# Moving two of nine row sums of a softmax from ScalarE's accumulator to GpSimd, and a flush add from VectorE to ScalarE and GpSimd

### Which function is being tuned?

```python
q = jnp.einsum('dc,bcn->bnd', Wq, xf) + bq
k = jnp.einsum('dc,bcn->bdn', Wk, xf) + bk[:, None]
v = jnp.einsum('dc,bcn->bdn', Wv, xf) + bv[:, None]
attn = jnp.einsum('bnd,bdm->bnm', q, k)
attn = jax.nn.softmax(attn, axis=-2)
out = jnp.einsum('bcm,bnm->bcn', v, attn)
return out.reshape(B, C, H, W) + x
```

### Which lines change?

ScalarE's exponents of chunks 0 and 1 lose their accumulator. GpSimd adds these two kept chunks up instead: for each tile four halving additions bring both from 1024 to 64 columns, and for each group five more halvings and one last addition bring them to one column, written to `ssum`. All flushes but the last are copied out of PSUM by ScalarE and added to `x_sb` by GpSimd; the last one stays on VectorE.

```diff
+    FOLDED = 2
+    FOLDS = (BANK, BANK // 2, BANK // 4, BANK // 8)
+    TAIL_FOLDS = (32, 16, 8, 4, 2)
...
 # TensorE, reuse of a flush's buffer
-                        pe.wait_ge(flush_added, count(r - BUFFERS, "flush"))
+                        pe.wait_ge(flush_copied, count(r - BUFFERS, "flush"))
...
 # ScalarE
+            def copy_flush(r):
+                i = SLOTS[r][1]
+                act.wait_ge(flush_mm, i + 1)
+                if i >= 2:
+                    act.wait_ge(flush_in_x, i - 1)
+                nc.scalar.activation(flushed[:, i % 2, :], buffer(r)[:, 0, 0:EXTRA], ACT.Copy).then_inc(flush_copied, 1)
...
                 if kind == "flush":
+                    if t < NF - 1:
+                        copy_flush(r)
                     continue
...
+                        act.wait_ge(own_folded, len(FOLDS) * (t - P_RING) + 1)
...
-                nc.scalar.activation(to, scores, ACT.Exp, bias=negm[:, s, n, j:j + 1],
-                                     accum_out=ssum[:, s, n, j:j + 1]).then_inc(t_exp, 1)
+                if j < FOLDED:
+                    nc.scalar.activation(to, scores, ACT.Exp, bias=negm[:, s, n, j:j + 1]).then_inc(t_exp, 1)
+                else:
+                    nc.scalar.activation(to, scores, ACT.Exp, bias=negm[:, s, n, j:j + 1],
+                                         accum_out=ssum[:, s, n, j:j + 1]).then_inc(t_exp, 1)
...
 # VectorE
+                dve.wait_ge(tail_folded, (len(TAIL_FOLDS) + 1) * NG)   (last_inverse)
...
-                    dve.wait_ge(flush_mm, t + 1)
-                    if t:
-                        dve.wait_ge(flush_added, t)
+                    if t < NF - 1:
+                        continue
...
 # GpSimd
+            def fold(t):
+                n = t - GROUPS[GROUP_OF[t]].start
+                pool.wait_ge(t_exp, t * NJ + FOLDED)
...
+                source = p1(t)[:, 0:FOLDED, :]
+                for k, width in enumerate(FOLDS):
+                    if k:
+                        pool.wait_ge(own_folded, len(FOLDS) * t + k)
+                    to = tails[:, n, :, :] if width == FOLDS[-1] else folded[:, :, 0:width]
+                    nc.gpsimd.tensor_tensor(to, source[:, :, 0:width], source[:, :, width:2 * width], ALU.add)\
+                        .then_inc(own_folded, 1)
+                    source = folded[:, :, :]
+            def fold_tails(i):
+                n, s = len(GROUPS[i]), i % 2
...
+                for k, width in enumerate(TAIL_FOLDS):
...
+                    nc.gpsimd.tensor_tensor(tails[:, 0:n, :, 0:width], tails[:, 0:n, :, 0:width],
+                                            tails[:, 0:n, :, width:2 * width], ALU.add).then_inc(tail_folded, 1)
...
+                nc.gpsimd.tensor_tensor(ssum[:, s, 0:n, 0:FOLDED], tails[:, 0:n, :, 0], tails[:, 0:n, :, 1], ALU.add)\
+                    .then_inc(tail_folded, 1)
             def scale_sums(i):
...
+                pool.wait_ge(tail_folded, (len(TAIL_FOLDS) + 1) * (i + 1))
...
+            def add_flush(i):
+                pool.wait_ge(flush_copied, i + 1)
...
+                nc.gpsimd.tensor_tensor(xs, flushed[:, i % 2, :], xs, ALU.add).then_inc(flush_in_x, 1)
...
                     scale_sums(i - 1)
                     weigh_v(i - 1)
+                fold(t)
                 (copy of the odd columns of chunk 2, as before)
+                if t == GROUPS[i].stop - 1:
+                    fold_tails(i)
+                if t in FLUSH_AT:
+                    add_flush(FLUSH_AT[t])
```

More of the change, by code:

```diff
@@ L114, in attention_kernel @@
     BUFFERS = 3
+    FOLDED = 2
+    FOLDS = (BANK, BANK // 2, BANK // 4, BANK // 8)
+    TAIL_FOLDS = (32, 16, 8, 4, 2)
+    assert 2 * FOLDS[0] == JW and FOLDS[-1] == 2 * TAIL_FOLDS[0] and FOLDED < OWN_CHUNKS
     GT1 = 4
@@ L220, in attention_kernel @@
             weight = sb("weight", [128, GT1, OWN_CHUNKS], F32, l1)
+            folded = sb("folded", [128, FOLDED, BANK], F32, l1)
+            tails = sb("tails", [128, GT1, FOLDED, BANK // 8], F32, l1)
+            flushed = sb("flushed", [128, 2, EXTRA], F32, l1)
         ps = ctx.enter_context(nc.psum_tensor("ps", [128, 8, BANK], F32))
@@ L245, in attention_kernel @@
         extra_kept, fill_mm, flush_mm, flush_added, own_added = (sem(n) for n in ("extra_kept", "fill_mm", "flush_mm", "flush_added", "own_added"))
+        own_folded, tail_folded = sem("own_folded"), sem("tail_folded")
+        flush_copied, flush_in_x = sem("flush_copied"), sem("flush_in_x")
         result_out = sem("result_out")
@@ L445, in _ @@
             parts = [(k * BANK, (k + 1) * BANK, own_added, k + 1) for k in range(OWN_BLOCKS)]
-            parts += [(OWN_BLOCKS * BANK, OWN, flush_added, NF)]
+            parts += [(OWN_BLOCKS * BANK, OWN, flush_added, 1)]
             for at, end, done, n in parts:
@@ L1022, in last_inverse @@
                 dve.wait_ge(t_exp, T * NJ)
+                dve.wait_ge(tail_folded, (len(TAIL_FOLDS) + 1) * NG)
                 nc.vector.tensor_tensor_reduce(out=scaled[:, s, 0, :], in0=factor[:, s, 0, :], in1=ssum[:, s, 0, :],
@@ L1045, in _ @@
                 if kind == "flush":
[L1046 to L1050, removed]
-                    dve.wait_ge(flush_mm, t + 1)
-                    if t:
-                        dve.wait_ge(flush_added, t)
+                    if t < NF - 1:
+                        continue
+                    last_inverse()
+                    weigh_last_v()
+                    for k in range(OWN_BLOCKS):
+                        add_own(k)
+                    dve.wait_ge(flush_mm, NF)
+                    dve.wait_ge(flush_in_x, NF - 1)
                     xs = x_sb[:, OWN_BLOCKS * BANK:OWN]
@@ L1121, in differences @@
                                         negm[:, s, 0:n, :], ALU.subtract).then_inc(m_diff, 1)
+            def fold(t):
+                n = t - GROUPS[GROUP_OF[t]].start
+                pool.wait_ge(t_exp, t * NJ + FOLDED)
+                if t:
+                    pool.wait_ge(own_folded, len(FOLDS) * t)
+                if n == 0 and t:
+                    pool.wait_ge(tail_folded, (len(TAIL_FOLDS) + 1) * GROUP_OF[t])
+                source = p1(t)[:, 0:FOLDED, :]
[8 more added lines that the diff above has]
+                n, s = len(GROUPS[i]), i % 2
+                pool.wait_ge(own_folded, len(FOLDS) * GROUPS[i].stop)
+                if i >= 2:
+                    pool.wait_ge(m_scaled, i - 1)
+                at = (len(TAIL_FOLDS) + 1) * i
+                for k, width in enumerate(TAIL_FOLDS):
+                    if at + k:
+                        pool.wait_ge(tail_folded, at + k)
+                    nc.gpsimd.tensor_tensor(tails[:, 0:n, :, 0:width], tails[:, 0:n, :, 0:width],
+                                            tails[:, 0:n, :, width:2 * width], ALU.add).then_inc(tail_folded, 1)
+                pool.wait_ge(tail_folded, at + len(TAIL_FOLDS))
+                nc.gpsimd.tensor_tensor(ssum[:, s, 0:n, 0:FOLDED], tails[:, 0:n, :, 0], tails[:, 0:n, :, 1], ALU.add)\
+                    .then_inc(tail_folded, 1)
             def scale_sums(i):
@@ L1174, in weigh_v @@
                     weight[:, 0:n, :].unsqueeze(3).broadcast_to((128, n, OWN_CHUNKS, C)), ALU.mult).then_inc(vw_done, 1)
+            def add_flush(i):
+                pool.wait_ge(flush_copied, i + 1)
+                if i:
+                    pool.wait_ge(flush_in_x, i)
+                xs = x_sb[:, OWN_BLOCKS * BANK:OWN]
+                nc.gpsimd.tensor_tensor(xs, flushed[:, i % 2, :], xs, ALU.add).then_inc(flush_in_x, 1)
             pool.wait_ge(y_done, 2 * THIRDS)
```

### Where does the old version spend its time?

How to read it: one execution, slowest core, us unless ns; L and a number is a source line. 1 busy time by engine, 2 the same in 40 slices (tenths; PEclk the granted TensorE clock), 3 DMA queues, 4 the chain that set the end, 5 groups by cost and what they waited for, 6 DMA issues and landing times.

```text
span 1863.7 us, 26477 instructions; the slowest of 8 cores (1859.4 to 1863.7 us)
## 1 busy us (share of the span) xinstructions
PE 1741.3 (93%) x9514; PEld 887.0 (48%) x9514; DVE 1804.8 (97%) x1911; ACT 1728.1 (93%) x2403; POOL 393.3 (21%) x569
## 2 busy tenths in 40 slices
PE   9999999999999999999999988888888888888889
PEld 6666666654444444444444444433333333333334
DVE  6999999999999999999999989999999999999998
ACT  7888888889999999999999969999999999999998
POOL 3472220012222122221222221101110100101111
PEclk9999999999999999999999999999999999999999
DMA  5000000003444344442444440000000000000000
GB/s 113 1 1 1 1 1 2 1 1 68 69 71 68 55 69 69 70 72 51 69 69 66 67 87 1 1 1 1 1 1 1 1 1 1 1 1 1 1 1 13
DMA packets 45307, 54.19 MB, mean 29 GB/s; under 512 B 4168, under 2 KB 43352, under 8 KB 45176
## 3 DMA queue, kind: packets, MB, share of 16 engines
q0 software_dynamic: 29328, 40.71, 13.4%
q1 hardware_dynamic: 15848, 11.79, 3.0%
HBM read 2.87 MB, written 0.59 MB: 2 GB/s over the span
## 4 chain that ended last, share of the span: by engine, by line
PE 56%; ACT 29%; issue 7%; DVE 7%; POOL 0%; DVEq 0%; ACTq 0%
ACT ps L880 19%; PE ps L474 18%; PE ps L546 17%; PE ps L555 15%; DVE negm L978 4%; ACT p_third L880 4%; ACT p_late L880 3%; PE ps L519 2%; PE ps L661 1%; ACT p_early L880 1%; DVE psum_p L965 1%; PE ps L719 1%; DVE absd L927 1%; ACT p L817 1%; PE ps L694 1%
## 5 line engine op out<-in xcount | busy, mean ns | idle before, releaser
L978 DVE TENSOR_REDUCE negm<-ps 128x1 f32<-128x1024 f32 x648 | 740.9, 1216 | 10.7 <-PE ps L661 9.9
L661 PE MATMUL ps<-qs,th 128*128 128x512 f32 x1296 | 474.2, 447 | 102.2 <-ACT ps L880 63.3
L880 ACT ACTIVATE ps<-ps,negm 128x1024 f32<-128x1024 f32 x432 | 470.1, 1088 | 0.5
L817 ACT ACTIVATE p<-ps 128x1024 f32<-128x1024 f32 x432 | 411.3, 1027 | 26.4 <-PE ps L546 23.9
L965 DVE TENSOR_TENSOR psum_p<-p,psum_p 128x1536 f32<-128x1536 f32 (+1 forms) x286 | 429.9, 1556 | 5.1 <-ACT p L817 5.1
L927 DVE CUSTOM_DVE_ANT_1 absd<-ps,absd 128x920 f32<-128x920 f32 (+1 forms) x360 | 380.3, 1115 | 15.9 <-PE ps L474 13.8
L474 PE MATMUL ps<-psd,th 128*128 128x460 f32 (+3 forms) x1440 | 375.2, 399 | 2.8 <-DVE part L927 1.8
L546 PE MATMUL ps<-th,ph 98*128 98x512 f32 x1296 | 362.5, 414 | 2.0 <-DVE part L927 1.4
L661 PEld LDWEIGHTS ps<-qs,th 128*128 128x128 f32 x1296 | 193.1, 188 | 354.2 <-ACT ps L880 222.4
L765 ACT ACTIVATE absd<-ps 128x920 f32<-128x920 f32 (+1 forms) x360 | 323.7, 939 | 27.0 <-PE ps L474 11.2
L546 PEld LDWEIGHTS ps<-th,ph 98*128 98x128 f32 x1296 | 227.1, 189 | 179.5 <-ACT p L817 89.9
(11 more groups left out here) (109 smaller groups left out, 950.9 us busy)
## 6 DMA issues: line engine op xcount, KB each, us to landing
q<-p POOLq DMA_DIRECT2D x138, 192.0 KB, 3.0
q<-p_more POOLq DMA_DIRECT2D x69, 192.0 KB, 3.0
x_sb<-x SPq DMA_DIRECT2D x9, 256.0 KB, 6.7
qs<-warm SPq DMA_DIRECT2D x12, 144.0 KB, 2.4
th<-warm SPq DMA_DIRECT2D x1, 1152.0 KB, 14.7
psd<-warm SPq DMA_DIRECT2D x1, 1152.0 KB, 19.6
qs<-warm SPq DMA_DIRECT2D x1, 1152.0 KB, 8.4
qs<-qk SPq DMA_DIRECT2D x12, 96.0 KB, 2.2
```

The lines of the kernel that those rows point to most:

```text
L661: mm = nc.tensor.matmul(buffer(r)[:, c, :], th[:, t * 128:(t + 1) * 128], qs[:, at:at + BANK], start=True, stop=True)
L817: nc.scalar.activation(p_pair(pair)[:, j * 2 * BANK:(j + 1) * 2 * BANK], ps[:, bank:bank + 2, :].rearrange("p a n -> p (a n)"), ACT.Exp).t ...
L880: nc.scalar.activation(to, scores, ACT.Exp, bias=negm[:, s, n, j:j + 1], accum_out=ssum[:, s, n, j:j + 1]).then_inc(t_exp, 1)
L978: nc.vector.tensor_reduce(negm[:, s, n, j:j + 1], buffer(r).rearrange("p a n -> p (a n)"), AX.X, ALU.max, negate=True).then_inc(t_max, 1)
```

### What were the times without the change?

| | |
|---|---|
| time, median of 3 runs | 1893.15 us (1863.68 to 2001.55) |
| the profiled execution's own time, and its span | 1866.85 us, 1863.7 us |
| VectorE busy | 1804.8 us (97%) |
| TensorE busy | 1741.3 us (93%) |
| ScalarE busy | 1728.1 us (93%) |
| GpSimd busy | 393.3 us (21%) |
| row maximum of a chunk (L978), 648 of them | 740.9 us busy, 10.7 us idle before them |
| exponent with its sum, result left in PSUM (L880), 432 | 1088 ns each |
| exponent without a sum in the first layer (L817), 432 | 1027 ns each |

### What did the forecast say?

The prediction took VectorE to bound the last stage. From 1863.7 to 1866.9 us before, less 0 to 3 us, plus up to 0.5 for the single tiles at the end, it forecast 1863 us, range 1850 to 1881.

### Did it help?

About level: a run takes 0.47% more time than it did.

The kernel after takes 1873.14 us (median of 11 runs, 1872.18 to 1986.67), the kernel before, beside it, 1865.73 us (1862.77 to 2001.55). The ratio is 1.0047, with a 95% interval of 1.0036 to 1.0058: slower by 0.0047 x 1865.7 = 8.8 us. The highest times are of disturbed executions, which the ratio leaves out. The profiled execution took 1873.43 us.

A forecast was written before the change was run, and what follows sets the result against it.

The forecast's parts named there:

- VectorE sets the steady pace: Last stage: VectorE's row maxima set the pace, 1.137 us each without a gap between flushes; ScalarE is nearly as full but follows.
- The size of the saving: ScalarE's exponents without sums: about 0.09 us less for each of 144, some 13 us, not on VectorE's path.
- the flush is neutral: At a flush: VectorE's 17 removed additions, 5.0 us, stood where it waits anyway; idle time only grows from 0.47 to about 0.76 us.
- The size of GpSimd's work: GpSimd's additions per tile: 1,920 columns at 1.92 ns, 3.7 us; with other work about 5 to 6 of 10.2 us.
- the sums are ready before a group's end: GpSimd's sums in the last stage: ready before a group's end; only single tiles at the end slip, up to 0.5 us.
- The strongest way to a slower end: GpSimd's additions slow half of VectorE's 648 maxima by 0.12 us: 39 us more, 1903 us; slower by over 2% given 0.07.

### Why was the prediction wrong?

The forecast was 1863 us, no change or a touch faster; the kernel became slower by a ratio of 1.0047 (1.0036 to 1.0058), 8.8 us. The main cause is that GpSimd's additions for the first two tiles of the stage, each of which is a group of its own, stand in GpSimd's list ahead of everything from which the group's normalising sum is made: they begin late, and 7.1 us pass before the small differences of maxima, from which ScalarE makes the group's factors, can follow. With these two tiles left to ScalarE's accumulator and all else as changed, the ratio is 1.0006 (0.9996 to 1.0016); with these two tiles alone on GpSimd and all else as before, it is 1.0056 (1.0038 to 1.0074).

- **That VectorE sets the steady pace held.** 33 maxima took 37.45 us, 1.135 each, against 1.137 before. On one core followed through both traces, the stretch from the third group's reciprocal to that of tiles 68 and 69 took 694.75 us before and 694.53 us after. So all that ScalarE was spared in 144 exponents, put at 13 us, and VectorE in 17 additions was worth about 0.2 us there: by the median ScalarE's exponents still start 1.13 us apart, about as the maxima do. The size of the saving, 0.09 us each, came out about right by luck. It set the distance of two starts (1.11 us) against the mean length (1.03) of an exponent of the first layer; the recorded length of these exponents didn't fall (1113 ns with the sum, 1115 without). But where ScalarE has nothing to wait for, two of them take 2.10 us together instead of 2.22.
- **That the flush is neutral held.** VectorE's idle time there grew from 0.47 to 0.71 us (0.76 forecast), since its addition had stood in a wait for TensorE. The flush part alone gave a ratio of 1.0010 (0.9990 to 1.0031).
- **The size of GpSimd's work was too small, 3.7 us a tile.** It took the cost of a column from the scaling of `v`, 1473 ns for 768. The four additions took 2.37 + 1.27 + 0.73 + 0.46 = 4.83 us a tile, plus 0.08 us between each two. The Trainium skill's "GPSIMD Engine Reference", section "3.1 Elementwise — side-by-side cycle accounting", measures such an addition of 2048 columns at 4497 ns; half of that, an estimate, is 2.25 us for 1024 columns, near the 2.37 us here. In the steady tiles of 10.2 us this still fits: from 1300 to 1700 us GpSimd was busy for 249.6 of 400 us, and where the trace was read it stood idle for 2.6 to 4.8 us ahead of a tile's additions.
- **The step that failed is "the sums are ready before a group's end. Only the single tiles at the end may slip by up to 0.5 us".** The end did as it said: from tiles 68 and 69 to the last addition the kernel after takes 23.78 us against 23.52, 0.26 us more. But the stage has two groups of one tile at its start too, and these the prediction never looked at. There the list of GpSimd leaves no slack. Tile 0's additions come behind the last bias of `v` and start 3.3 us after the group's minimum of maxima (1107.67 against 1104.42), though the exponents that they take were done at 1095.6 and GpSimd had stood idle for 4.44 us ahead of that bias; 7.1 us after their start come the differences. ScalarE waited 3.65 us for them, TensorE 4.22 us for a buffer, VectorE 3.12 us for the sum. Tile 1's additions come behind the scaling of `v` for tile 0, which waits for a reciprocal placed after tile 1's chunk 6, where later groups have it after chunk 2; they start 3.4 us ahead of their group's minimum, and VectorE waited another 1.96 us. The last tile but one, a group of one tile too, has them start 5.8 us ahead of its minimum, and there VectorE's reciprocal had no wait. So the late start of 7.1 us of work is what costs, not the size of the group alone. Another order of GpSimd's list wasn't run; to move only the differences ahead would by the trace bring tile 0's reciprocal forward by some 0.5 us, an estimate, since the sum needs the additions as well. On that core the delay is 3.0 us at the first reciprocal, 7.0 at the second, 8.6 at the third and 8.7 at the end.
- **The clock followed, it didn't lead.** After TensorE had stood still for 4.22 us its granted clock was 0.50 of full speed from 1116 to 1120 us, that is 1.2 GHz, and a pair of scores took 1.22 us instead of 0.73. With TensorE kept at work there the clock stayed at 1.00 and VectorE's second reciprocal came only 0.18 us earlier (1126.36 against 1126.54), the first 0.20, so the first 7 us are GpSimd's chain. How much of the last 1.6 us is the clock stays open, since that run's added products made a wait of their own; its ratio was 1.0040 (1.0025 to 1.0055).
- **The strongest way to a slower end was the wrong one.** It had GpSimd's additions slow half of the maxima by 0.12 us, 39 us in all; no row gave the 0.12. The maxima took 1.135 us each beside them, against 1.137 without, so there was no such effect. The Trainium skill's "SBUF — State Buffer", section "Who interferes with whom", says that a VectorE instruction with at most one SBUF input, outside its two-port modes, doesn't contend with GpSimd; the maxima read PSUM, and the trace agrees.

### What carries over to other kernels?

When work goes to an engine with idle time, don't ask only whether it fits into the mean tile; go through that engine's list and find what stands behind the new work that others wait for, and do so for the first, the smallest and the last group, not for the steady one. Here 70 of 72 tiles could carry 4.8 us more for nothing, and two cost 0.5% of the kernel, because there the new work began too late, behind other entries of the list, while its results were needed soonest. And where the engine that was relieved isn't the one that sets the pace, expect nothing from the relief, so that any new wait, however rare, is a net loss.

### What did the runs show of the hardware?

GpSimd's addition of two full operands took 2.31 ns a column (2370 ns for 1024), where its scaling with repeated operands takes 1.92 ns (1473 ns for 768); which of the differences in operands makes this wasn't tried. Halving to ever fewer columns soon stops paying: five dependent additions, of 64 columns down to 4, took 1.50 us for one tile, and 2.29 us for four tiles with four times the columns.
